# Padding lanes of a mixture-of-experts gather: one shared row against a row for each lane

## What was changed

For a place without a token the sum over the one-hot products is 0. Before, adding 2048 to everything gave such places row 2048. After, the tokens of the upper half carry ids one higher, so that no token's value is 0; the pad is told by that 0, the upper half is set back by one, and lane p of every pad place gets row 32 p (TOKT is 32). Lanes of one tile thus fetch different rows, and a lane fetches the same row in every tile. It takes three more VectorE operations of 128x320 in each `positions`, and two small ones at the start.

```diff
--- before.py
+++ after.py
@@ -70,6 +70,7 @@
         iota_hi = sb("iota_hi", [P, NT + 1], F16)
         expert17 = sb("expert17", [P, E], F32)
         tok_id = sb("tok_id", [P, TOKT], F32)
+        pad_row = sb("pad_row", [P, 1], F32)
 
         stats = sb("stats", [P, TT, 6], F32)
         mean_var = sb("mean_var", [P, TT, 2], F32)
@@ -130,6 +131,7 @@
         oh_hi = [part(NT // 2).bitcast(F16) for _ in range(OH)]
         up_to = [part(NT // 2 + 1).bitcast(F16)[:, 0:NT + 1] for _ in range(OH)]
         step_d = part(NT)
+        step_g = part(NT)
         hi_half = part(SLOTS)
         hi_f = part(SLOTS)
         lo_f = part(SLOTS)
@@ -529,7 +531,7 @@
 
             def positions(f):
                 act_e.wait_ge(half_ready, f + 1)
-                act_e.wait_ge(consts16, 4)
+                act_e.wait_ge(consts16, 6)
                 for i in range(SLOTS):
                     n = f * SLOTS + i
                     if i % TOPK in UP:
@@ -691,8 +693,15 @@
             dve.wait_ge(consts_set, 11)
             nc.vector.tensor_copy(iota_lo[:, :], pos_u[:, 0:P]).then_inc(consts16, 1)
             nc.vector.tensor_copy(iota_hi[:, :], hi_i[:, :]).then_inc(consts16, 1)
-            nc.vector.tensor_scalar(tok_id[:, :], pos_u[:, P:P + TOKT], float(-HALF_TOK), None, ALU.add
+
+            half = TOKT // 2
+            nc.vector.tensor_scalar(tok_id[:, 0:half], pos_u[:, P:P + half], float(-HALF_TOK), None, ALU.add
                                     ).then_inc(consts16, 1)
+            nc.vector.tensor_scalar(tok_id[:, half:TOKT], pos_u[:, P + half:P + TOKT], float(1 - HALF_TOK), None,
+                                    ALU.add).then_inc(consts16, 1)
+
+            nc.vector.tensor_scalar(pad_row[:, :], pos_u[:, P:P + 1], float(TOKT), float(-HALF_TOK),
+                                    ALU.mult, ALU.add).then_inc(consts16, 1)
             nc.vector.tensor_scalar(expert17[:, :], pos_u[:, P + TOKT:P + TOKT + E], float(1 << 17), None, ALU.mult
                                     ).then_inc(consts16, 1)
 
@@ -874,7 +883,7 @@
                 dve.wait_ge(pos_step, s0 + 6)
                 nc.vector.tensor_copy(lo_f[:, :], pos_i).then_inc(lo_ready, 1)
                 dve.wait_ge(lo_ready, f + 1)
-                dve.wait_ge(consts16, 4)
+                dve.wait_ge(consts16, 6)
                 for i in range(SLOTS):
                     n = f * SLOTS + i
                     if n >= OH:
@@ -890,15 +899,24 @@
                                         ).then_inc(erow_ready, 1)
                 dve.wait_ge(hot_used, SLOTS * (f + 1))
 
-                nc.vector.tensor_scalar(step_s, up_ps[:, 1:NT + 1], -0.5, float(HALF_TOK), ALU.mult, ALU.add
-                                        ).then_inc(idx_step, 1)
-                dve.wait_ge(idx_step, 3 * f + 1)
+                s0 = 6 * f
+                nc.vector.tensor_scalar(step_s, up_ps[:, 1:NT + 1], -0.5, None, ALU.mult).then_inc(idx_step, 1)
+                dve.wait_ge(idx_step, s0 + 1)
                 nc.vector.tensor_tensor(step_s, idx_ps[:, 0:NT], step_s, ALU.add).then_inc(idx_step, 1)
-                dve.wait_ge(idx_step, 3 * f + 2)
+                dve.wait_ge(idx_step, s0 + 2)
                 nc.vector.scalar_tensor_tensor(out=step_d, in0=up_ps[:, 0:NT], scalar=0.5, in1=step_s,
                                                op0=ALU.mult, op1=ALU.add).then_inc(idx_step, 1)
-                dve.wait_ge(idx_step, 3 * f + 3)
-                nc.vector.tensor_copy(idx[:, :], step_d).then_inc(idx_ready, 1)
+                dve.wait_ge(idx_step, s0 + 3)
+                nc.vector.tensor_scalar(step_s, step_d, 0.0, pad_row[:, 0:1], ALU.is_equal, ALU.mult
+                                        ).then_inc(idx_step, 1)
+                nc.vector.tensor_scalar(step_g, step_d, 0.0, float(HALF_TOK), ALU.is_le, ALU.add
+                                        ).then_inc(idx_step, 1)
+                dve.wait_ge(idx_step, s0 + 4)
+                nc.vector.tensor_tensor(step_s, step_s, step_d, ALU.add).then_inc(idx_step, 1)
+                dve.wait_ge(idx_step, s0 + 6)
+
+                nc.vector.scalar_tensor_tensor(out=idx[:, :], in0=step_g, scalar=-1.0, in1=step_s, op0=ALU.add,
+                                               op1=ALU.add).then_inc(idx_ready, 1)
 
             def eT_out(n, par):
                 dve.wait_ge(eT_in_psum, KH * n + 2)
```

## What the kernel has to compute

```python
def _L0_ffn_ref(hidden_states, router_w, gate_up_proj, down_proj, ...):
    h = hidden_states.reshape(-1, h_dim)                  # 4096 x 256
    ...                                                   # shared expert
    probs = jax.nn.softmax(jnp.dot(h, router_w.T), axis=-1)
    top_vals, top_idx = lax.top_k(probs, TOP_K)           # 8 of 64
    top_vals = top_vals / jnp.sum(top_vals, axis=-1, keepdims=True)
    comb = jnp.zeros((T, E), h.dtype).at[jnp.arange(T)[:, None], top_idx].add(top_vals)
    def body(acc, xs):
        wgu, wd, w_e = xs
        g, u = jnp.split(jnp.dot(h, wgu.T), 2, axis=-1)   # wgu 128 x 256
        eo = jnp.dot(jax.nn.silu(g) * u, wd.T)            # wd 256 x 64
        return (acc + eo * w_e[:, None], None)
    expert_out, _ = lax.scan(body, jnp.zeros_like(h), (gate_up_proj, down_proj, comb.T))
    return (expert_out + shared).reshape(b, s, h_dim)

x = x + 0.5 * _L0_ffn_ref(_layernorm(x, axis=-1), ...)
x = x + _L0_attn_ref(_layernorm(x, axis=-1), ...)
x = x + 0.5 * _L0_ffn_ref(_layernorm(x, axis=-1), ...)
```

## Where the time went without the edit

| | before |
|---|---|
| time, median of 3 | 2131.22 us (2130.02 to 2132.66) |
| the profiled execution's own time | 2128.6 us |
| its span | 2125.9 us |
| PE busy | 1407.3 us (66%) |
| VectorE busy | 1064.4 us (50%) |
| ScalarE busy | 657.5 us (31%) |
| GpSimd (POOL) busy | 1124.7 us (53%) |
| mean granted TensorE clock | 0.816 of full speed |

### Its profile

How to read it: one execution, slowest core, us unless ns; L and a number is a source line. 1 busy time by engine, 2 the same in 40 slices (tenths; PEclk the granted TensorE clock), 3 DMA queues, 4 the chain that set the end, 5 groups by cost and what they waited for, 6 DMA issues and landing times.

```text
span 2125.9 us, 30803 instructions
## 1 busy us (share of the span) xinstructions
PE 1407.3 (66%) x8000; PEld 1058.5 (50%) x8001; DVE 1064.4 (50%) x3298; ACT 657.5 (31%) x1345; POOL 1124.7 (53%) x1203
## 2 busy tenths in 40 slices
PE   3786799999998424557688548799999996000000
PEld 3662388888886302234345423688888874000000
DVE  5569733443432345567765689334334432333333
ACT  2327633333332101223333249233333332000000
POOL 1000277767665377777700000666776763777776
PEclk7668899999998756778889769899999998555555
DMA  9100066666669433333300530466666686334333
GB/s 319 62 21 1 26 185 193 195 195 196 196 194 127 121 106 101 103 111 107 109 21 11 188 70 1 141 195 191 196 193 193 195 162 126 114 115 125 115 114 113
DMA packets 152783, 278.97 MB, mean 131 GB/s; under 512 B 21958, under 2 KB 112265, under 8 KB 151436
## 3 DMA queue, kind: packets, MB, share of 16 engines
q0 software_dynamic: 55296, 151.07, 28.0%
q1 hardware_dynamic: 97420, 127.17, 18.6%
HBM read 181.68 MB, written 96.47 MB: 131 GB/s over the span
## 4 chain that ended last, share of the span: by engine, by line
PE 49%; DVE 15%; POOL 15%; DMA 10%; issue 8%; ACT 2%; POOLq 0%; DVEq 0%; ACTq 0%; SPq 0%
PE bank L1300 14%; PE bank L1319 14%; POOL wd L465 14%; PE bank L1281 6%; DVE work L883 5%; DMA xn_dram<-work 3%; DMA work<-xn_dram,idx 3%; PE bank L1310 3%; PE bank L1199 2%; DMA wd<-y_dram,pos_u 2%; PE bank L1376 2%; DVE work L886 2%; PE bank L1416 2%; DVE x L953 1%; POOL work L452 1%
## 5 line engine op out<-in xcount | busy, mean ns | idle before, releaser
L452 POOL DMA_INDIRECT work<-xn_dram,idx x640 | 605.0, 945 | 670.9 <-DVE idx L901 392.8
L465 POOL DMA_INDIRECT wd<-y_dram,pos_u x512 | 502.8, 982 | 211.2 <-issue 137.1
L953 DVE SCALAR_TENSOR_TENSOR x<-wd,w,x 128x256 f32<-128x256 f32 x512 | 237.4, 482 | 266.5 <-DMA wd<-y_dram,pos_u 266.5
L1300 PE MATMUL bank<-wgu,work 128*128 x2560 | 340.2, 288 | 3.9 <-DVE work L906 3.9
L1319 PE MATMUL bank<-wd,work 64*128 x1280 | 324.3, 394 | 21.1 <-ACT work L555 3.6
L1300 PEld LDWEIGHTS bank<-wgu,work 128*128 128x128 f32 x2560 | 309.1, 197 | 58.5 <-issue 58.5
L1319 PEld LDWEIGHTS bank<-wd,work 64*128 64x128 f32 x1280 | 230.1, 189 | 87.3 <-issue 58.3
L921 DVE COPY work<-bank 128x512 f32<-128x512 f32 x160 | 110.7, 692 | 238.2 <-PE bank L1319 238.2
L913 DVE SCALAR_TENSOR_TENSOR work<-work,bank 128x256 f32<-128x256 f32 x160 | 67.4, 422 | 304.2 <-PE bank L1310 210.5
L1281 PE MATMUL bank<-ident,work 128*128 128x128 f32 x1280 | 169.2, 276 | 39.0 <-DMA work<-xn_dram,idx 39.0
L550 ACT ACTIVATE work<-bank 128x256 f32<-128x256 f32 x160 | 61.5, 384 | 369.8 <-PE bank L1300 369.8
(11 more groups left out here) (162 smaller groups left out, 1397.3 us busy)
## 6 DMA issues: line engine op xcount, KB each, us to landing
y_dram<-work SPq DMA_DIRECT2D x160, 512.0 KB, 3.4
wgu<-in_gate_up SPq DMA_DIRECT2D x8, 2048.0 KB, 19.1
work<-xn_dram,idx POOLq DMA_INDIRECT x640, 3.6
wd<-in_down SPq DMA_DIRECT2D x4, 2048.0 KB, 41.1
xn_dram<-work SPq DMA_DIRECT2D x16, 512.0 KB, 3.3
wd<-y_dram,pos_u POOLq DMA_INDIRECT x512, 2.8
result<-x SPq DMA_DIRECT2D x8, 512.0 KB, 3.5
x<-in_x SPq DMA_DIRECT2D x1, 3072.0 KB, 13.1
```

Source lines behind the costliest of these rows:

```text
L452: nc.gpsimd.indirect_dma_start(out=xg[t % RING], out_offset=None, in_=xn_dram, in_offset=bass.IndirectOffsetOnAxis(ap=idx[:, t:t + 1], axis=0)
L465: nc.gpsimd.indirect_dma_start(out=yb[i % YR], out_offset=None, in_=y_dram, in_offset=bass.IndirectOffsetOnAxis(ap=pos_u[:, at_col:at_col ...
L953: nc.vector.scalar_tensor_tensor(out=x[:, t, :], in0=yb[i % YR], scalar=w8[:, w:w + 1], in1=x[:, t, :], op0=ALU.mult, op1=ALU.add).then_in ...
L1300: i = nc.tensor.matmul(gu_ps[par][:, t * P:(t + 1) * P], eT[par][:, k, t * P:(t + 1) * P], wgu[:, bass.ds(e + k * E * P, P)], start=(k == ...
```

## On the chip

Faster: a run takes 1.7% less time than it did.

| | before | after |
|---|---|---|
| time, median of 4 | 2130.62 us (2125.77 to 2132.66) | 2094.31 us (2093.06 to 2095.37) |
| ratio | | 0.9833, 95% interval 0.9815 to 0.9850 |
| span of the profiled execution | 2125.9 us | 2091.1 us |

The change takes 36.3 us off, 1.7%. One execution of a kernel differs from the next by some us (2125.77 to 2132.66 before), so the two profiled spans, 34.8 us apart, need not show the same difference as the medians. In the changed kernel the gathers are on L454, the transposes on L1299, the gate/up products on L1318, the down products on L1337. First the page: the slices, and the group of the transposes.

What follows compares the result with a forecast made beforehand. PE was taken to bound the body of stage 1, and gathers of one row to slow the tails. Removing 37 us and adding 3 for index operations gave 2131.2 - 37 + 3 = 2097 us, range 2086 to 2110.

Steps and rivals of the forecast that it cites:

- Which resource ended the tail: Tail of the expert stages: DMA engines at 1.03 with only 121 GB/s, read as the cost of reading one row.
- the two slow stretches: Ends of both stages: 9 blocks take 67.7 instead of 48.6 us, 7 take 52.7 instead of 37.8; 19.1 and 14.9 us.
- the pace of the body: Both stages: with distinct rows a pad tile costs what a full tile costs, about 5.4 us a block.
- the passes behind them: Passes behind the last gathers: waits cost PE its clock, 0.83 against 1.00, put at 3 us more.
- The clock: Tail: waits lower PE's clock to 0.83 against 1.00, priced at 3 us for passes behind the last gathers.
- The added operations: Before each first gather: three VectorE operations of 128x320, up to 0.49 us each, 1.5 us a stage, 3 in all.
- The way to the other side: Tails: rows 32 KB apart may collide as one row does; tails stay, 2134 us; chance of slower 0.06.
- many reads of one row: Tail gathers: in empty tiles all 128 lanes fetch row 2048, claimed to cost more engine time for fewer bytes.

## Looking back

### Why the prediction was right, and what it didn't see

The prediction was 2097 us, 2086 to 2110; measured were 2094.31 us, from 2130.62. In what follows a pad is a place of a tile that holds no token, a block is four tiles, the body is the long stretch of a stage in which blocks take 5.4 us each, and the tail is its slow end: the last 9 blocks of stage 1 and the last 7 of stage 2.

**Main cause.** The gain comes from the gathers of tiles without a token, at the end of each expert stage. Before, 128 lanes of every such tile read row 2048, and this kept the DMA engines full: the gathers alone took 84.2% of the engines' time from 640 to 680 us for 2.73 MB, against 31.8% for 3.97 MB after. That the slow tiles are the empty ones fits their number: routing the reference's default inputs, worked out apart from the runs, leaves 34 tiles of stage 1 and 26 of stage 2 without a token, 8.5 and 6.5 blocks at the end of the list. With the new instructions kept but every pad place on row 2048 again, the kernel took 2133.23 us and its 9 last blocks of stage 1 took 67.7 us, as before the change; with a row for each lane they take 48.5. So the rows made the difference, and not the renumbered ids or anything else in the diff.

**Which resource ended the tail.** The prediction read it from two stretches of the same stage: in the body PE was busy 97.9 of 100 us with DMA at 0.65 and 194 GB/s, in the tail PE 17.3 of 20 us with DMA at 1.03 and 121 GB/s. More engine time for fewer bytes means that each transfer got dearer, and not that there was more to move. After, the tail shows 19.65 of 20 us, 0.59 and 184 GB/s. This step was right.

**The size of the gain.** It counted the blocks in the two slow stretches and set 5.4 us for each, the pace of the body: 19.1 and 14.9 us, and 3 us for the passes behind them at a lower granted clock. Measured from the first gather to the last matmul, stage 1 lost 21.7 and stage 2 15.1 us, 36.8 in all against 37 predicted. The terms did less well than the sum. The two slow stretches lost 19.2 and 14.9 us, as said. But the passes behind them lost 2.6 us in stage 1 and gained 0.9 in stage 2, where the changed kernel's last down products ran slow (2.96 us) and those of before did not (2.00): 1.7 us and not 3. Another 1.0 us came at the start of stage 2, where the last gather of the first block landed in 2.81 us instead of 3.78; nothing in the change is shown to have caused that.

**The clock.** The prediction saw that the waits cost TensorE its clock, and priced that only behind the slow stretches. Most of it was inside them: for the same blocks PE was busy 54.9 and 44.1 us before and 47.5 and 37.0 after, 14.4 us of the 34.1 that the stretches lost, at a granted clock of 0.90 and 0.87 against 1.00. The sum held because it took the whole length of the stretches, waits and slow matmuls together. Counting PE's waits alone would have given 19.7 us.

Why the pace of the body is the right measure: a full tile costs the DMA engines as much as a pad tile with distinct rows (8.6% against 8.0% of the window for each MB), and the body left a third of their time free, so the tail fell back on the bound of PE.

**Pads in part-filled tiles.** Some 20% of all places are pads (8192 of 40960), and on the default inputs about half of them lie in part-filled tiles (3840 and 4864). Those gave nothing: from the first gather of stage 1 to the transposes at which the slow stretch begins or would begin it is 385.0 us before and after. In the body the DMA engines had slack before and after, at 0.65, and PE busy 97.9 and 97.8 of 100 us. The prediction counted nothing there, and was right.

**The added operations.** The prediction put three operations of 128x320 at 1.5 us a stage, 3 us in all. The trace shows 1.22 in stage 1, and so 2.4 in all. The whole of the change without the spread rows cost 5.1 us (1.9 to 8.1) by the times; what lies between 2.4 and 5.1 isn't settled. The one-hot operations are longer in the changed kernel (319 ns instead of 306), but their stretch is not: from the first of them to the first index operation it is 78.0 us in both kernels. With the small tile of pad rows moved to the end of the memory they took 312 ns, so the shifted addresses aren't shown to be the reason.

Both sides of the sum thus came out near: 36.8 us gained in the stages and 2.4 added give a net of 34.4, and the profiled spans differ by 34.8. The medians of the times differ by 36.3; the 1.5 us between is within the spread of single executions.

**The way to the other side was nearer than it seemed.** The prediction named, as its strongest danger, that rows 32 KB apart may meet at one place as one row does. With 128 of them this doesn't happen. But with 8 rows 32 KB apart the kernel took 2118.34 us, and with 8 rows 1 KB apart 2094.63; with one row for each tile it took 2123.74 us at 32 KB from tile to tile, and 2096.53 at 1 KB. The prediction's words "many reads of one row" were thus right for this case and too narrow as a cause: 128 lanes on one row were nearly harmless when the next tile's row lay 1 KB on, and eight different rows were nearly as dear as one when they lay 32 KB apart. A reading that fits every choice of rows but the 128 of the change itself is that the reads of a moment get dear when they meet at few places of the memory, and that rows 32 KB apart can share a place where neighbours don't. No run looks at such places directly, and in both pairs the slow kernel also took its rows from row 0 on and its fast partner from row 2048 on, so this stays argued.

The Trainium skill has a row on this in "DMA: Bandwidth & Descriptors", section "Latency and other measured facts": copies with a row pitch of 4 MiB for each partition ran at 103 GB/s, and at 214 once 4 KiB were added to the pitch; it calls the aliasing of memory channels behind it an inference. The runs here agree in kind, that the pitch of rows read together matters, and show it at a smaller distance and with few rows: 8 rows at 32 KB are slow (2118.34 us) where 8 rows at 1 KB are not (2094.63), while 128 rows at 32 KB are fast (2094.31). None of these runs looks at a pitch of MiB, and none shows what in the memory it is that is shared.

**Left open.** Why 128 rows at 32 KB are fast while 8 are slow. The 128 rows span 4 MB and the 8 rows 224 KB, so the former may reach places that the latter don't; no kernel with 16, 32 or 64 such rows was tried. It doesn't touch the main cause. Also open is whether in the two pairs the distance alone counts or also where the rows begin (the change's 128 rows begin at row 0 too, and are fast), and what makes up the 5.1 us beyond 2.4.

### What to carry to other kernels

That nobody uses the data of a pad doesn't make its gather free. Give pad lanes addresses that differ, neighbouring rows or rows over the whole table, as both were fast here, and be wary of a few rows at a distance like the 32 KB that was slow here. In the profile look for a stretch in which the DMA share is near 1 while GB/s fall, and price it by the pace of the same loop elsewhere; take the whole length of the stretch, for a wait can also slow the matmuls behind it. Pads inside a stretch that another engine bounded were worth nothing here.

### What the runs showed of the hardware

- A gather of 128 rows of 1 KB that all name one row lands in 8.9 us (from issue to arrival, median from 640 to 700 us), where one with distinct rows lands in 3.7. Its engine time for each MB is 3.9 times as high (30.8% against 8.0% of the window). The stores of the same stretch suffer with it: 9.0 us to land instead of 3.5, while the DMA engines' share stood at 0.99 to 1.03 with the gathers and stores together.
- 128 reads of one row aren't dear by themselves: when each tile's row lies 1 KB from the last tile's, the landing is 4.4 us, and 8.0 us when it lies 32 KB away.
- Short waits can be enough to move the granted clock of TensorE. In the tail of stage 1 before the change PE waited 1.2 to 2.4 us for a gather in six of nine blocks. After three of these waits (2.3, 2.4 and 2.0 us) the gate/up products of the block took 3.78 us instead of 2.05; after the other three (1.2, 2.3 and 2.0) they did not. The granted clock was 0.66 from 650 to 660 and from 680 to 690 us, a mean between the levels of 2.4 and 1.2 GHz, and 1.00 in the stretches of 10 us between. In the changed kernel, with no such waits, it was 1.00 from 620 to 680 us.
